# Final scores of a sequence recommender: table pieces visited in a fixed cycle, in steps of 64 sequences

### What is the reference?

```python
item_emb = lut[seq]                       # 1024 x 200 rows of the table
u = item_emb @ s_w + s_b                  # 4 capsules of 128
for _ in range(3):
    capsule_b = jnp.where(m == 0, -10000.0, capsule_b)
    c = softmax(capsule_b, axis=1)
    v = squash(einsum('bks,bksd->bkd', c, u))
    capsule_b = capsule_b + einsum('bksd,bkd->bks', u, v)
att = einsum('bd,bkd->bk', lut[seq[:, -1]], v)
final = einsum('bk,bkd->bd', softmax(att), v)
score = final @ emb_table.T               # 1024 x 100000
```

### What was edited?

The fixed shares go. The 100 pieces pass in a fixed cycle, and each visit of a piece takes all finished sequences that have not met it, counted in halves of 64. The order is worked out when the program is built: a visit begins in a body only if at least one half (bodies before the sixth) or two halves are waiting, and if load and stores fit in 18.5 MB for that body. A visit's halves are taken in pairs as before, 128 sequences by 500 columns for each product; an odd half is one product of 64 sequences by 1000 columns, made by two products of 64 sequences into the two halves of one bank, and stored by two DMAs of 64 rows by 500 columns. The gaps take up to 5, 6, 3, 4, 7, 6, 6 and 5 products (42 in all). Empty lines are left out of the diff.

```diff
@@ -42,7 +42,10 @@
 RSQRT_C0, RSQRT_C1 = 0.703952253, 0.703952253 * 2.38924456
-SHARES = ((0, 1), (1, 2), (3, 2), (5, 3))
+HALF = P // 2
+HALVES = BATCH // HALF
 PIECE = 1000
 COLS = 500
 SPLITS = PIECE // COLS
@@ -50,42 +53,61 @@
 RING = 4
 SLOTS = 5
 SCORE_BANKS = 3
-FILL = (4, 6, 3, 4, 6, 5, 6, 4)
+FILL = (5, 6, 3, 4, 7, 6, 6, 5)
+BODY_BYTES = 18500000
+EARLY, LEAST_EARLY, LEAST = 6, 1, 2
 BEFORE_EXP = 2
 LAST_BODY = NG + 1
-PER_TILE = P // G
-OF_SHARE = [n * NPIECE * SPLITS for _, n in SHARES]
-TOTAL = sum(OF_SHARE)
-assert TOTAL == BATCH // P * NPIECE * SPLITS
-def locate(n):
-    s = 0
-    while n >= OF_SHARE[s]:
-        n -= OF_SHARE[s]
-        s += 1
-    q, left = divmod(n, SHARES[s][1] * SPLITS)
-    return s, q, *divmod(left, SPLITS)
-def groups_needed(s):
-    return (SHARES[s][0] + SHARES[s][1]) * PER_TILE
-def planned():
-    plan, n = {}, 0
+TOTAL = HALVES * NPIECE
+def scheduled():
+    visits, plan = [], {}
+    met, left, n = [0] * NPIECE, 0, 0
+    load, store = P * PIECE * 4, HALF * PIECE * 4
     for i in range(LAST_BODY + 1):
+        room = BODY_BYTES
         for gap, most in enumerate(FILL):
-            first = n
-            while n < TOTAL and n - first < most:
-                done = i - 2 + (gap >= 6)
-                if groups_needed(locate(n)[0]) > done:
-                    break
-                n += 1
+            first, done = n, max(0, i - 2 + (gap >= 6)) * G // HALF
+            while n - first < most and room >= store:
+                q = len(visits) % NPIECE
+                least = min(LEAST_EARLY if i < EARLY else LEAST, HALVES - met[q])
+                if left == 0:
+                    if done - met[q] < max(least, 1) or room < load + store:
+                        break
+                    left = done - met[q]
+                    visits.append((q, met[q], left))
+                    met[q] = done
+                    room -= load
+                left, n, room = left - 1, n + 1, room - store
             plan[i, gap] = (first, n - first)
-    return plan, n
+    while min(met) < HALVES:
+        q = len(visits) % NPIECE
+        visits.append((q, met[q], HALVES - met[q]))
+        met[q] = HALVES
+    return visits, plan, n
+def blocks(first, halves):
+    whole, half = divmod(halves, 2)
+    return [(HALF * first + m * P, SPLITS) for m in range(whole)] + [(HALF * (first + 2 * whole), 1)] * half
+VISITS, PLAN, IN_BODIES = scheduled()
+PRODUCTS, LANDING = [], []
+_at = [0] * SLOTS
+for _v, (_q, _first, _halves) in enumerate(VISITS):
+    for _m, (_row, _n) in enumerate(blocks(_first, _halves)):
+        PRODUCTS += [(_v, _m, _c, len(LANDING)) for _c in range(_n)]
+        _at[len(LANDING) % SLOTS] += 16 if _n == SPLITS else 32
+        LANDING.append(_at[len(LANDING) % SLOTS])
+assert len(PRODUCTS) == TOTAL
 def chunk_tiles(c):
@@ -220,7 +242,6 @@
         LOADS = 5
         MADE = 1
-        plan, in_bodies = planned()
         block = ctx.enter_context(nc.Block())
         def gathers(i):
@@ -241,28 +262,31 @@
             sp.dma_start(wt_sb[:, :], w_t).then_inc(loaded, 16)
             def load(number):
-                q, r = number % NPIECE, number % RING
+                q, r = VISITS[number][0], number % RING
                 sp.dma_start(tab[r][:, :], table_t[:, q * PIECE:(q + 1) * PIECE]).then_inc(tab_in[r], 16)
-            loads = len(SHARES) * NPIECE
             for number in range(RING):
                 load(number)
-            store = 0
-            for s, (first, tiles) in enumerate(SHARES):
-                for q in range(NPIECE):
-                    for m in range(tiles):
-                        row = (first + m) * P
-                        sp.wait_ge(copied, SPLITS * (store + 1))
-                        sp.dma_start(out[row:row + P, q * PIECE:(q + 1) * PIECE], score[store % SLOTS][:, :])\
-                            .then_inc(stored[store % SLOTS], 16)
-                        store += 1
-                    number = s * NPIECE + q + RING
-                    if number < loads:
-                        load(number)
+            store = done = 0
+            for number, (q, first, halves) in enumerate(VISITS):
+                for row, products in blocks(first, halves):
+                    done += products
+                    from_slot, landed = score[store % SLOTS], stored[store % SLOTS]
+                    sp.wait_ge(copied, done)
+                    if products == SPLITS:
+                        sp.dma_start(out[row:row + P, q * PIECE:(q + 1) * PIECE], from_slot[:, :]).then_inc(landed, 16)
+                    else:
+                        for c in range(SPLITS):
+                            at = q * PIECE + c * COLS
+                            sp.dma_start(out[row:row + HALF, at:at + COLS], from_slot[c * HALF:(c + 1) * HALF, 0:COLS])\
+                                .then_inc(landed, 16)
+                    store += 1
+                if number + RING < len(VISITS):
+                    load(number + RING)
             for m in range(SLOTS):
-                sp.wait_ge(stored[m], 16 * ((store - 1 - m) // SLOTS + 1))
+                sp.wait_ge(stored[m], LANDING[(store - 1 - m) // SLOTS * SLOTS + m])
         @block.gpsimd
         def _(pool):
@@ -284,23 +308,29 @@
         @block.tensor
         def _(pe):
             def product(n):
-                s, q, m, c = locate(n)
-                number = s * NPIECE + q
+                number, m, c, _ = PRODUCTS[n]
+                _, first, halves = VISITS[number]
                 r = number % RING
-                if q == 0 and m == 0 and c == 0:
-                    pe.wait_ge(final_done, groups_needed(s))
                 if m == 0 and c == 0:
+                    pe.wait_ge(final_done, (first + halves) * HALF // G)
                     pe.wait_ge(tab_in[r], 16 * (number // RING + 1))
                 if n >= SCORE_BANKS:
                     pe.wait_ge(copied, n - SCORE_BANKS + 1)
-                row = (SHARES[s][0] + m) * P
-                nc.tensor.matmul(sc[n % SCORE_BANKS][:, 0:COLS], final_t[:, row:row + P],
-                                 tab[r][:, c * COLS:(c + 1) * COLS], start=True, stop=True).then_inc(scored, 1)
+                row, products = blocks(first, halves)[m]
+                bank = sc[n % SCORE_BANKS]
+                if products == SPLITS:
+                    nc.tensor.matmul(bank[:, 0:COLS], final_t[:, row:row + P], tab[r][:, c * COLS:(c + 1) * COLS],
+                                     start=True, stop=True).then_inc(scored, 1)
+                    return
+                for c in range(SPLITS):
+                    last = nc.tensor.matmul(bank[c * HALF:(c + 1) * HALF, 0:COLS], final_t[:, row:row + HALF],
+                                            tab[r][:, c * COLS:(c + 1) * COLS], start=True, stop=True)
+                last.then_inc(scored, 1)
             def fill(i, gap):
-                first, count = plan[i, gap]
+                first, count = PLAN[i, gap]
                 for n in range(first, first + count):
                     product(n)
@@ -473,23 +503,23 @@
                     turn_logits(i, 1)
                 front(i, 11)
                 front(i, 12)
-            for n in range(in_bodies, TOTAL):
+            for n in range(IN_BODIES, TOTAL):
                 product(n)
         @block.scalar
         def _(act):
             def copy_score(n):
-                _, _, _, c = locate(n)
-                st = n // SPLITS
-                if c == 0 and st >= SLOTS:
-                    act.wait_ge(stored[st % SLOTS], 16 * (st // SLOTS))
+                _, _, c, store = PRODUCTS[n]
+                slot = store % SLOTS
+                if c == 0 and store >= SLOTS:
+                    act.wait_ge(stored[slot], LANDING[store - SLOTS])
                 act.wait_ge(scored, n + 1)
-                nc.scalar.activation(score[st % SLOTS][:, c * COLS:(c + 1) * COLS], sc[n % SCORE_BANKS][:, 0:COLS], ACT.Copy)\
+                nc.scalar.activation(score[slot][:, c * COLS:(c + 1) * COLS], sc[n % SCORE_BANKS][:, 0:COLS], ACT.Copy)\
                     .then_inc(copied, 1)
             def scores(i, gap, first=0, last=1000):
-                at, count = plan[i, gap]
+                at, count = PLAN[i, gap]
                 for n in range(at + min(first, count), at + min(last, count)):
                     copy_score(n)
```

### What does the profiler show before the change?

One profiled execution on the slowest core, in us unless ns is written; L12 is line 12 of the kernel. 1 busy time (PEld: TensorE's weight loads), 2 busy tenths in 40 slices (PEclk: granted clock), 3 DMA queues, 4 the chain that ended last, 5 costly groups with the idle time before them and its releaser, 6 DMA issues.

```text
span 2674.2 us, 47078 instructions
## 1 busy us (share of the span) xinstructions
PE 2317.7 (87%) x18176; PEld 1333.7 (50%) x18176; DVE 841.5 (31%) x3239; ACT 1293.8 (48%) x2625; POOL 1513.7 (57%) x1607
## 2 busy tenths in 40 slices
PE   1556578998876899999999999999999999999999
PEld 1344445555554555555555555555555444444443
DVE  1244433333454344434444344434433100000000
ACT  1122134555422455555555555555554566666666
POOL 7777777777777777777777777777770000000000
PEclk9877779999977999999999999999999999999999
DMA  3111149999811788888888888888886899999999
GB/s 106 54 53 54 53 162 344 348 356 340 306 54 54 261 283 277 287 287 280 295 282 286 285 291 275 289 283 292 285 285 237 313 402 405 402 396 398 401 396 379
DMA packets 224941, 724.32 MB, mean 271 GB/s; under 512 B 44880, under 2 KB 45008, under 8 KB 224720
## 3 DMA queue, kind: packets, MB, share of 16 engines
q1 hardware_dynamic: 173520, 616.36, 62.3%
q0 software_dynamic: 51200, 104.96, 12.9%
HBM read 311.54 MB, written 409.60 MB: 270 GB/s over the span
## 4 chain that ended last, share of the span: by engine, by line
PE 55%; POOL 25%; issue 9%; DVE 5%; ACT 4%; DMA 3%; SPq 0%; ACTq 0%
PE sc L299 41%; POOL x L279 25%; PE c L351 4%; PE c L394 4%; DMA scores<-score 2%; PE ft L321 2%; ACT score L488 2%; PE c L380 2%; DVE inv L739 1%; PE c L366 1%; DVE c_b L751 1%; DVE logit L633 0%; PE c L407 0%; DVE total L738 0%; ACT s_tr L529 0%
## 5 line engine op out<-in xcount | busy, mean ns | idle before, releaser
L279 POOL DMA_INDIRECT x<-table,idx x1600 | 1513.1, 946 | 491.8 <-issue 487.5
L299 PE MATMUL sc<-tab,final_t 128*128 128x500 f32 x3200 | 1458.1, 609 | 15.9 <-DMA tab<-table_t 11.5
L488 ACT ACTIVATE score<-sc 128x500 f32<-128x500 f32 x1600 | 916.4, 587 | 542.8 <-PE sc L299 447.3
L299 PEld LDWEIGHTS sc<-tab,final_t 128*128 128x128 f32 x3200 | 605.4, 197 | 736.5 <-issue 571.9
L321 PE MATMUL ft<-fixed,x 128*128 128x128 f32 x1600 | 275.8, 300 | 174.6 <-DMA x<-table,idx 174.6
L321 PEld LDWEIGHTS ft<-fixed,x 128*128 128x128 f32 x1600 | 201.3, 160 | 204.2 <-DMA x<-table,idx 172.9
L646 DVE TENSOR_REDUCE sum_ab<-xt 128x8 f32<-128x1536 f32 x128 | 220.8, 1745 | 55.2 <-ACT xt L520 55.1
L516 ACT ACTIVATE xt<-ft 128x512 f32<-128x512 f32 x256 | 152.9, 597 | 144.6 <-PE ft L321 140.4
L394 PE MATMUL c<-xt,q_pad 128*32 128x192 f32 x4096 | 207.1, 361 | 4.0 <-ACT q_all L540 1.1
L394 PEld LDWEIGHTS c<-xt,q_pad 128*32 128x32 f32 x4096 | 137.8, 122 | 65.5 <-ACT q_all L540 16.1
L351 PE MATMUL c<-x,c_a 128*32 128x129 f32 x4096 | 147.8, 304 | 22.8 <-DVE c_c L633 21.1
(11 more groups left out here) (88 smaller groups left out, 1304.1 us busy)
## 6 DMA issues: line engine op xcount, KB each, us to landing
scores<-score SPq DMA_DIRECT2D x800, 500.0 KB
tab<-table_t SPq DMA_DIRECT2D x400, 500.0 KB
x<-table,idx POOLq DMA_INDIRECT x1600
idx<-index SPq DMA_DIRECT2D x1, 800.0 KB, 4.4
fixed<-consts SPq DMA_DIRECT2D x1, 458.0 KB, 5.2
w_sb<-w SPq DMA_DIRECT2D x1, 256.0 KB, 5.2
wt_sb<-w_t SPq DMA_DIRECT2D x1, 256.0 KB, 5.1
b_rows<-bias_rows SPq DMA_DIRECT2D x1, 64.0 KB, 5.2
```

The lines of the kernel that those rows point to most:

```text
L279: pool.indirect_dma_start(x[g % X_BUFS][:, t, 0:HID], None, table, bass.IndirectOffsetOnAxis(ap=idx[:, g * NT + t:g * NT + t + 1], axis=0) ...
L299: nc.tensor.matmul(sc[n % SCORE_BANKS][:, 0:COLS], final_t[:, row:row + P], tab[r][:, c * COLS:(c + 1) * COLS], start=True, stop=True).the ...
L488: nc.scalar.activation(score[st % SLOTS][:, c * COLS:(c + 1) * COLS], sc[n % SCORE_BANKS][:, 0:COLS], ACT.Copy)\
```

### How fast was the old version?

| | before |
|---|---|
| median of 3 runs | 2670.74 us (2667.87 to 2673.26) |
| profiled execution | 2676.06 us, span 2674.2 us |
| TensorE (PE) busy | 2317.7 us, 87% of the span |
| weight loads (PEld) busy | 1333.7 us, 50% |
| VectorE (DVE) busy | 841.5 us, 31% |
| ScalarE (ACT) busy | 1293.8 us, 48% |
| GpSimd (POOL) busy | 1513.7 us, 57% |
| HBM read, written | 311.54 MB, 409.60 MB |

### What did the forecast say?

GpSimd's gathers (62.7 us a body) and TensorE (59.2 us) were taken to bound the bodies, TensorE at 0.853 us a product the tail. 2671 - 208 + 60 + 40 = 2563, set to 2550 us for covered waits, between 2495 and 2605.

### Faster or slower?

New time over old: 1.0134, so slower.

The kernel takes 2711.02 us after the change (2699.67 to 2712.39) against 2672.0 us before (the median with a fourth run added): ratio 1.0134, 95% interval [1.0116, 1.0153]. It became 39 us slower.

The account below looks back on a forecast made before the run.

Parts of the forecast that it names:

- the price of the bodies: Loop bodies: four more products are 3.4 us, so some 24 full bodies grow by about 2.5 us each, 60 us in all.
- the counts: Whole plan: about 1214 products in bodies and 386 left, some 440 visits, about 240 odd halves; 208 us off the tail.
- the strongest rival: Odd halves: their two 64-sequence products run one after the other, 205 us more, about 2755 us; chance of slower 0.05.
- the early bodies: First bodies of the loop: they move about 350 GB/s, near the first share's 337; no added time was given for them.
- the full bodies: Some 24 bodies with 42 products: each grows by about 2.5 us, as waits for VectorE are hardly covered; 60 us.
- the bodies between the shares: Bodies where the old plan stalled between shares: gathers take 62.7 us a body; no growth of their own was stated.
- the end: After the last body: about 43 visits for one or two halves, 102 us at 400 GB/s against TensorE's 62; 40 us more.

### Why the prediction failed

**The measured outcome.** 2550 us was forecast and 2711 us was measured. The step that failed is the price of the bodies: the prediction gave back 60 us for them, and they cost 182. The products left the end as counted, but the last group closed (had its 32 sequences finished) 182 us later (2297.2 instead of 2115.1 us) while the end shrank by only 147 us (559.1 to 412.2 us). Three costs make the change a loss, each shown by a run: bursts of one-half visits in the early bodies (2666.6 us when they are spread over the gaps), 42 instead of 38 products in bodies whose TensorE was already full (2671.6 us with 38), and loads for few halves at the end (2667.1 us when the last 57 visits load 128 columns instead of 1000). Any one of them removed brings the kernel back to the time before within 0.3%, so the loss needs all three. With the first two removed the kernel takes 2648.2 us, 1.0% less than before: the idea gains once the bursts and the extra products are out.

**Right: the counts.** 1214 products in bodies, 386 left, some 440 visits and 240 odd halves (64 sequences that are left over from the pairs) were counted; they are 1214, 386, 453 and 238. That the two 64-sequence products of an odd half run side by side was right too. With the second product left out, a lone odd half takes 1.05 us instead of 1.06 and the kernel 2701.4 us, so the strongest rival, a pair in sequence at 205 us, is out.

**Failed: the early bodies.** The prediction said that they move about 350 GB/s, near a rate that the first share had moved without holding the gathers, and put no cost on them. The average over a body was no bound. There a visit is one half: one product, a new one every 0.84 us, for 768 KB of load and store. The gaps there take 3 to 6 products in a row, four pieces are ready, a load took 5.7 us from its issue to its landing (294.45 to 300.11 us in the trace), and TensorE, which works in order, stands with the routing behind it: 48.2 us in all. A part of the new products did find idle time: from 165 to 495 us TensorE's waits for gathers fell from 66.0 to 25.3 us. From the first to the fifth close the time grew by 66 us, for 51 more products that at 0.853 us were worth 44 us at the end. Spread over eight gaps of three, the same 24 products for a body (with five visits of the body before put off) gave back 44 us; with the loads of these visits cut to an eighth it was 37 us. So it is the landing of the loads within a burst, not the issuing queue alone and not the bytes of the body as a whole. The granted clock is no reason: from the first to the fifth close it was 0.76 before the change and 0.79 after.

**Failed in size: the full bodies.** Forecast: 24 bodies grow by 2.5 us, because a part of the four products would hide in waits. The body grew from 63.2 to 66.9 us, 3.7 us, and no wait was covered: TensorE waited 44.5 us for VectorE's result from 1000 to 2060 us, and 44.0 us before the change. With 38 products it was 63.0 us again, with about as many lone odd halves as after the change. That run has 45 visits, and so loads, fewer, but DMA is at 0.84 of its time or less in the full bodies with 38 products or 42. The four products at 0.853 us are 3.4 us; how the remaining 0.3 us divide between the odd halves and the rest was not measured.

**Missed: the bodies between the shares.** From the 9th to the 13th close the old plan had only 48 products, and the bodies ran at 57.9 us, shorter than the gathers' 62.7, because TensorE was behind (66.5 us a body from the 5th to the 9th close) and caught up. The prediction took 62.7 us as the least that a body can take everywhere, and 2.5 us more as the growth of each of these four. With 168 products they take 68.8 us: 43.5 us more, where 10 were forecast. That is still a gain, since 120 products are worth 102 us at the end.

**Failed in size: the end.** 40 us were forecast for late visits with few halves, from a count of 43 visits with one or two halves. The plan has 27 of these, and the same sum gives 26 us for them. The end took 412 us for 403 products, 68 us over TensorE's 0.853 us each, where before the change it was 9 us over (559 us for 645). TensorE stood still for 42 us of it, and for 8 us before the change. Light loads for the last 57 visits shortened the last 146 products from 180.5 to 141.9 us. The forecast had taken 400 GB/s; the trace shows 366 to 384 in the last 300 us. The rate falls where visits have an odd half. The first row here holds the 15 visits of four halves, the second the 15 visits of three (busy time and instructions of PE, PEld, DVE, ACT and POOL, then granted clock, DMA share, GB/s):

```profile
2528.80:2585.20 56.40, 53.40 (x120) 21.11 (x119) 0.00 (x0) 32.22 (x60) 0.00 (x0) 1.00 1.02 404
2585.20:2640.50 55.30, 44.43 (x122) 13.12 (x120) 0.00 (x0) 24.61 (x46) 0.00 (x0) 1.00 0.97 346
```

A visit of three halves moves a sixth less than one of four and takes about as long. Whether that comes from the stores of odd halves, in rows of 2,000 bytes instead of 4,000, or from the half-filled slots was not tried.

**The sum, as measured.** 242 products fewer at the end are 206 us less at 0.853 us each (208 were forecast); the end loses 59 us of it (68 against 9; forecast 40); the bodies cost 182 us (forecast 60): 65 in the early ones, to the ninth close, that were put at nothing, and 117 after it. That is 35 us slower, the difference of the two profiled spans (2709.4 and 2674.2 us).

### What carries over to other kernels?

Moving work from a tail into a loop pays only as far as the loop's own limiting engine is idle there, and only what is left of the tail after its own limit counts: here a product cost 0.98 us in a full body (3.9 us for four, measured by taking them out) and 0.74 us at the end (69 us for 93). A budget of bytes for a whole body says nothing of a burst inside it; in an engine that works in order, one wait for a load delays all that stands behind, so small visits must be spread at the rate at which their loads land. Count for the last pass how much work each load still feeds.

### What did the runs show of the hardware?

- Four odd halves in a row took 3.57 us, under 0.9 us each, but one between full products costs more. Of a stretch of four products in the full bodies, between the same instructions before and after, all four full take 3.46 us from start to next start. With the second an odd half they take 3.81 us:

```profile
1556.75 1.10 PE L324 MATMUL sc<-tab,final_t 128*128 128x500 f32 x2
1557.78 1.06 PE L328 MATMUL sc<-tab,final_t 128*64 128x500 f32 x4
1558.77 1.94 PE L324 MATMUL sc<-tab,final_t 128*128 128x500 f32 x4
1560.55 0.49 PE L437 MATMUL c<-fixed,l_sb 128*128 128x128 f32 x3
```

  With half of the odd half's work left out it is still 3.80 us. So the 0.35 us go with the change between the two forms and back, not with the work; where the odd half stands first of five products, it is 0.15 us (4.45 instead of 4.30). The Trainium skill, TensorEngine Tiling (Array Packing), section Tiling Modes, says that changing the tiling mode drains TensorE. The trace agrees with that as far as the change costs time; it doesn't show what TensorE does in it.
- One queue spends 1.1 us on issuing two stores and 0.6 us on a load. With visits of one product of 0.84 us this is the slower of the two.
- In the early bodies, where TensorE often waits, the granted clock was 0.76 from 200 to 400 us against 0.96 to 0.98 in the full bodies. That is a mean of stretches at the full clock (2.4 GHz) and at half of it (1.2 GHz): the same four instructions of an odd half took 1.06 us at the one and 1.94 us at the other. What the waits took through the clock was not measured apart.
